# Six whole pieces instead of eight per set in the spectral application of a two-layer metaformer

## The edit

In each set the six products of the three full banks are issued as six whole pieces of 512 columns. Before, the second and fourth product were each cut into two halves of 256 columns, eight pieces in all. The pieces stood after steps 4, 8, 12, ..., 32; now they stand after steps ceil(32k/6): 6, 11, 16, 22, 27, 32. The small piece of a chunk of 13 quads stays after step 32. The matmuls of the make steps, the columns applied in total and the number of banks are the same.

```diff
-        SPLIT = (1, 3)
-
         def pieces(n):
 
             out = []
+            full = 2 * (CHUNK_QUADS[n] // GROUPS)
             for y, quads in banks_of(n):
                 for ri in range(2):
                     if quads < GROUPS:
                         out.append((y, quads, ri, slice(0, C), NQ))
-                        continue
-                    parts = 2 if 2 * y + ri in SPLIT else 1
-                    for h in range(parts):
-                        out.append((y, quads, ri, slice(h * 512 // parts, (h + 1) * 512 // parts), GB * (len(out) + 1)))
+                    else:
+                        out.append((y, quads, ri, slice(0, 512), -(-NQ * (len(out) + 1) // full)))
             return out
```

## The program it belongs to

```python
def _compute_spectral(u, sigma, phi, Mpp, Mpm):
    U_plus, U_minus = _stu_conv(phi, u, PADDED_SL)   # 16 FFT filters
    s = sigma ** SIGMA_POW
    out = jnp.einsum('btkd,k,kde->bte', U_plus, s, Mpp)
    out = out + jnp.einsum('btkd,k,kde->bte', U_minus, s, Mpm)
    return out
```

## The kernel as it stood

| what | before |
|---|---|
| time, median of 3 runs | 1155.96 us (lowest 1155.4) |
| the profiled execution | 1154.7 us span |
| PE / PEld / DVE / ACT busy | 1091.4 / 586.7 / 906.3 / 875.9 us |
| spectral application | about 810.8 to 1019 us of the span |
| in 838 to 863 us: PE / PEld / DVE / ACT busy | 25.00 / 13.82 / 16.21 / 14.29 us |
| granted TensorE clock, 810 to 1018 us | 1.00 |

### Its profile

One profiled execution on the slowest core, in us unless ns is written; L12 is line 12 of the kernel. 1 busy time (PEld: TensorE's weight loads), 2 busy tenths in 40 slices (PEclk: granted clock), 3 DMA queues, 4 the chain that ended last, 5 costly groups with the idle time before them and its releaser, 6 DMA issues. The chain is left out here.

```text
span 1154.7 us, 28566 instructions; the slowest of 8 cores (1147.5 to 1154.7 us)
## 1 busy us (share of the span) xinstructions
PE 1091.4 (95%) x12897; PEld 586.7 (51%) x12897; DVE 906.3 (78%) x1117; ACT 875.9 (76%) x832; POOL 17.5 (2%) x121
## 2 busy tenths in 40 slices
PE   6998999999999999999999999959999999989896
PEld 4544656554554543545543555435555555545542
DVE  5999999899999999999999999843766666603221
ACT  5998999999999999999999999922656555500210
POOL 1000000000000000000000000000000000200010
PEclk8998999999999999999999999989999999989998
DMA  6000003000003000001100000079211111259995
GB/s 170 2 23 23 2 1 102 2 1 2 2 2 92 12 1 2 2 2 45 58 2 2 2 1 4 27 203 249 103 30 32 33 32 33 67 134 329 343 321 212
DMA packets 27139, 78.04 MB, mean 68 GB/s; under 512 B 4094, under 2 KB 13248, under 8 KB 24920
## 3 DMA queue, kind: packets, MB, share of 16 engines
q1 hardware_dynamic: 24922, 72.21, 20.9%
q10 hardware_dynamic: 1648, 3.20, 1.0%
q0 software_dynamic: 448, 0.80, 0.3%
HBM read 66.75 MB, written 9.44 MB: 66 GB/s over the span
## 5 line engine op out<-in xcount | busy, mean ns | idle before, releaser
L631 PE MATMUL a_acc<-a_diff,a_selectors 128*32 128x378 f32 (+3 forms) x8704 | 700.8, 481 | 22.6 <-ACT a_diff L408 17.6
L408 ACT ACTIVATE a_diff<-a_z,a_neg 128x1512 f32<-128x1512 f32 (+2 forms) x488 | 707.1, 1551 | 11.4 <-PE a_acc L631 7.1
L631 PEld LDWEIGHTS a_acc<-a_diff,a_selectors 128*32 128x32 f32 x8704 | 363.6, 110 | 357.7 <-issue 220.1
L543 DVE TENSOR_SCALAR a_diff<-a_z,a_w 128x1458 f32<-128x1458 f32 (+2 forms) x536 | 496.7, 991 | 16.5 <-PE a_acc L631 15.5
L948 PEld LDWEIGHTS bm_gp<-h_hats,k_mat 128*128 128x128 bf16 x2048 | 92.6, 97 | 77.1 <-ACT h_gf L1041 37.5
L555 DVE SCALAR_TENSOR_TENSOR a_diff<-a_z,a_w,a_diff 128x1512 f32<-128x1512 f32 x64 | 114.7, 1792 | 1.0
L948 PE MATMUL bm_gp<-h_hats,k_mat 128*128 128x96 bf16 (+1 forms) x2048 | 112.2, 206 | 1.6 <-PEq L649 1.5
L1041 ACT ACTIVATE bm_gf<-bm_gp 128x384 f32<-128x384 f32 (+1 forms) x128 | 58.1, 496 | 47.1 <-PE bm_gp L948 46.9
L1009 DVE COPY h_gf<-bm_gp 128x384 f32<-128x384 f32 (+1 forms) x128 | 66.4, 561 | 32.8 <-PE bm_gp L948 32.7
L1009 DVE COPY bm_gf<-bm_gp 128x384 f32<-128x384 f32 (+1 forms) x128 | 66.7, 561 | 29.3 <-PE bm_gp L948 29.1
L1041 ACT ACTIVATE h_gf<-bm_gp 128x384 f32<-128x384 f32 (+1 forms) x128 | 56.7, 495 | 37.3 <-PE bm_gp L948 37.3
(11 more groups left out here) (225 smaller groups left out, 435.1 us busy)
## 6 DMA issues: line engine op xcount, KB each, us to landing
k_w1a<-in_w SPq DMA_DIRECT2D x10, 2048.0 KB, 21.1
a_cand<-in_mat SPq DMA_DIRECT2D x4, 2048.0 KB, 14.4
k_mat<-in_w SPq DMA_DIRECT2D x4, 2048.0 KB, 46.0
k_mat<-scratch_mat_parts SPq DMA_DIRECT2D x12, 512.0 KB, 29.8
scratch_mat_parts<-a_mpart SPq DMA_DIRECT2D x4, 768.0 KB, 5.3
scratch_utab<-h_gf SPq DMA_DIRECT2D x5, 576.0 KB, 9.3
bm_uc<-scratch_utab SPq DMA_DIRECT2D x5, 576.0 KB, 4.3
k_mat<-in_idft SPq DMA_DIRECT2D x2, 1274.0 KB
```

The lines of the kernel that those rows point to most:

```text
L408: act.activation(placed(n, g, t), image(t), ACT.Relu, bias=neg[:, t.j, t.tap, g:g + 1]).then_inc(act_tile, 1)
L543: dve.tensor_scalar(placed(n, g, t), image(t), scalar, None, ALU.max).then_inc(dve_tile, 1)
L631: mm = pe.matmul(to, selectors[:, t.j * PER_GROUP:(t.j + 1) * PER_GROUP], at, start=(n == 0), stop=(n == STEPS - 1), skip_group_check=True)
```

## Expected

TensorE was taken to bound the spectral application. Sets grow from 12.5 to 13.5 us, about 0.9 us more: +14 us over fifteen, the last saving 0.3 us, shaded to +13 us, giving 1169 us, range 1160 to 1175 us.

## On the chip

Slower: a run takes 2.2% more time than it did.

| timing | kernel before | changed kernel | ratio, 95% interval |
|---|---|---|---|
| first | 1155.4 and 1155.96 us | 1174.85, 1176.37 and 1186.09 us | 1.0216 [1.0158, 1.0274] |
| again, on another chip | 1164.92 us (median of 8) | 1179.03 us (median of 4) | 1.0117 [1.0098, 1.0135] |

What follows compares the result with a forecast made beforehand.

Steps and rivals of the forecast that it cites:

- TensorE sets the pace: In the spectral application TensorE is busy without a gap while ScalarE and VectorE wait; 12.5 us per set before.
- Fewer piece starts save 0.28 us per set: In each set's pieces, two extra starts go: 2 x (2 x 0.57 - 1.00) = 0.28 us saved.
- The fifth step waits for a bank: In runs of five or six make steps, four banks are free, so step five waits until the first is taken.
- the term for the longer runs: Make steps per set: runs of five at 1.13 or 1.22 us, six at 1.40; 7.5 us against 6.2.
- The sum itself: Spectral application: a set goes from 12.5 to 13.5 us, about 0.9 us more; +14 us over fifteen sets.
- The shading to 13 us: From stage to kernel end: the stage's loss reaches the end nearly whole, so +14 us was lowered to +13 us.

## Afterwards

### Why the prediction was too low

**The main cause of the measured outcome.** TensorE makes matrices in steps, each into one of four PSUM banks, and ScalarE or VectorE takes each made step out of its bank; a step needs the bank of the step four before it. With runs of five and six steps between the pieces, each run waits for takes that the kernel before had hidden behind a piece after every fourth step. The stage (the spectral application) grew from 206.8 to 227.1 us. In a variant with 12 quads in every chunk and the six whole pieces of the change, one more bank for the made steps, with nothing else changed, took the stage from 221.9 to 197.8 us, 24.1 us, and the time from 1167.94 to 1143.48 us. With the eight old pieces kept and only the runs made five and three steps long, the stage was already 16.4 us longer than before.

**TensorE sets the pace: right.** It was idle for 0.1 us in 206.8 before, and what it lost in the stage reached the kernel's time. 1176.37 us, the middle one of the first timing's three, is 20.7 us above the 1155.7 us of before. In the second timing the cores 0 to 3, which ran at nearly the same granted clock in both kernels (0.983 and 0.984), took 19.8 us more.

**Fewer piece starts save 0.28 us per set: right.** A piece of 512 columns takes 1.00 us and two halves 2 x 0.57 us, before and in the variants with 12 quads. The Trainium skill (Perfetto Trace Analysis, Matmuls) says that larger matmuls are more efficient than smaller ones, when possible; this trace agrees, with 0.14 us per merge. With five banks for the made steps, where few waits stand against it, six pieces took 3.3 us off the stage of the same kernel with eight pieces and four banks; 16 x 0.28 = 4.5 us was the sum.

**The fifth step waits for a bank: right in kind, sized too small.** This is the step that failed, the term for the longer runs. The prediction put runs of five at 1.13 us (1.22 where VectorE takes the first step) and runs of six at 1.40 us. In the changed kernel's trace they took 1.20, 1.28, and 1.45 to 1.51 us. The six runs of a set were 7.5 us of making in the prediction; measured they are 1.51 + 1.20 + 1.28 + 1.45 + 1.21 + 1.28 = 7.9 us, 0.4 us more a set and 6 us over fifteen sets. Over the whole stage of core 3 all runs together took 24.7 us more than before, where the prediction's own terms give 15 x (7.50 - 6.24) = 18.9 us.

The trace shows where a run of five was priced too low. The waiting fifth step's weights start 890.16 - 889.24 = 0.92 us into the run, and the next piece starts 0.28 us later, at 890.44. The predicted 1.13 us leave only 0.21 us for that, near 0.78 / 4 = 0.195 us, the average of a step in a run of four. But in a run of four only 0.71 us are weight loads, and some 0.08 us stand between the last of them and the piece, once a run. A waiting step has its loads of 0.20 us and all of the 0.08 us behind them.

**A term that was missing: copies of results at the change of set.** After an odd set of a chunk of 12 quads ScalarE first copies the last bank of results (0.60 us), and the takes of the next run start later. Before, the run of four did not wait for takes, and lasted 0.78 us there too. After, that run of six lasts 902.29 - 900.61 = 1.68 us instead of 1.51. Five such changes add 0.8 us, which is part of the 24.7 us. The two terms are together more than the 5.8 us between 24.7 and 18.9, because the runs of four before were longer than counted too: 0.80 us on average, with the chunks of 13 quads, instead of 0.78.

**The sum itself.** The terms as written give 4.00 + 2.28 + 6.24 = 12.5 us before and 7.50 + 6.00 = 13.5 us after, a difference of 0.98 us a set; the prediction wrote about 0.9 us and +14 us. Unrounded, its terms give 15 x 0.98 - 0.3 = 14.4 us, and the measured stage lost 20.3 us. The rounding down made the miss larger. The shading to 13 us was no large error: on cores with nearly equal clock 19.8 us of the stage's loss of some 20 us reached the end. The forecast was 1169 us with a range to 1175 us; the times of the first timing are 1174.85, 1176.37 and 1186.09 us. Some 16 us of the 1186.09 us are a granted clock of 0.77 on core 0, where core 5 had 0.96, behind the stage.

In the second timing the difference was 14.1 us, close to the forecast 13 us, with the same stage of 227.2 us. That is luck, and no evidence for the sum: cores 4 to 7 of that chip, which set the time, ran at a granted clock of 0.969 in the kernel before and 0.976 in the changed one, and on cores 0 to 3, at 0.983 and 0.984, the difference was 19.8 us.

### What to carry to other kernels

When a ring of n banks passes between TensorE and the engines that empty it, count the steps between two pieces of other work against the banks before laying work "evenly". Here, with four banks, runs of four steps did not wait (0.79 us) and in runs of five the fifth step waited for a take (1.20 us); with five banks a run of five did not wait either (0.95 us). A piece after every n-th step hid the takes, and an even spread of n + 1 or n + 2 steps did not. Price a step that waits alone by the row of such a step (here 0.28 us from its first weight load to the next piece), not by the average step of an unbroken run (0.195 us). Compare two kernels on cores that were granted the same clock. And to find whether a bubble is a matter of banks, give the ring one bank more and leave the rest alone.

### What was not expected of the hardware

- TensorE's busy time in the stage grew by 9.8 us (206.72 to 216.54) with 256 fewer matmul instructions and the clock at 1.00: single waits show only in part as idle time of PE. Four matmuls that waited alone stand as 0.34 us of busy time behind 0.55 us of idle time, while the weight loads of the same step show 0.69 us of idle time; sixteen matmuls of four steps in a row stand as 0.85 us. The idle time of the weight loads shows each wait, but 0.84 us in front of a load that follows a piece is the piece, not a wait.
- The granted clock of single cores differs behind the stage within one execution of the changed kernel: 0.77 on core 0 and 0.96 on core 5, 150.3 and 134.5 us for the same 705 matmuls. Differences of single whole-kernel times are not safe below that; the stage's length agreed within 1 us over the cores, in this execution and in that of the kernel before.
